# Whole token blocks per core, in four programs chosen by core number, for a transformer layer on eight cores

## What was changed

The tokens are shared out by whole blocks. The table OWN gives 9, 9, 7 and 7 blocks to the four cores of a sequence, and the program is emitted four times, each under a test of the core's number on every engine. A core's program loads, normalises and projects keys and values only up to its own last block: 20, 16, 28 and 32 blocks. A unit is now one own block with 4 heads, and its tiles run from the diagonal block down to block 0, two key blocks at a time; the mask is added on the diagonal block alone, as four matmuls of 128 columns. Query, gate and up projections take the own blocks in chunks of 3, 3 and 3 (384 columns each) or 4 and 3 (512 and 384). Dense and down projections go over output columns in nine pieces, of which two are 256 wide, with the last two or three pieces taken block by block. The ring has 12 slots in the programs with 9 blocks and 16 in the others, the buffers are placed anew for each program, own blocks are stored straight from the transposed tile, and residual and outputs move in smaller pieces. The diff, cut to its core:

```diff
-UNITS = [(kv, g) for kv in range(KVH) for g in range(NG - 1, -1, -1)]
-TILES = [(u, kv, g, t) for u, (kv, g) in enumerate(UNITS) for t in range(2 + 2 * g)]
...
+OWN = [
+    [19, 0, 18, 1, 17, 3, 16, 4, 5],
+    [15, 7, 14, 8, 13, 9, 12, 10, 11],
+    [27, 26, 25, 24, 23, 22, 21],
+    [31, 30, 2, 29, 28, 6, 20],
+]
+COLW = [512] * 6 + [256, 256, 512]
+COLO = [512 * c for c in range(6)] + [3072, 3328, 3584]
+CHUNK0 = [8 * c for c in range(6)] + [48, 52, 56]
+PER = [4] * 6 + [8, 8, 4]
...
+        self.NP = NP = len(own)
+        self.NK = max(own) + 1
+        self.NG = self.NK // 4
+        assert self.NK % 4 == 0 and own[0] == self.NK - 1
+        self.big = big = NP > 8
+        self.qch = [3, 3, 3] if big else [4, 3]
+        self.fch = [3, 3, 3] if big else [4, 3]
...
+        self.units = [(kv, p) for kv in range(KVH) for p in range(NP)]
+        self.NU = len(self.units)
+        self.tiles = []
+        self.tile0 = [0]
+        for u, (kv, p) in enumerate(self.units):
+            n = (own[p] + 2) // 2
+            self.tiles += [(u, kv, p, t) for t in range(n)]
+            self.tile0.append(self.tile0[-1] + n)
+        self.NT = len(self.tiles)
+        self.steps = self.tile0[NP]
...
+    def slot_of(self, p):
+        return self.NP - 1 - p
...
-            kv, half, h = k // 8, (1 if k % 8 < 4 else 0), k % 4
+            kc, h = k // 4, k % 4
+            kv, c = kc // R.nch, kc % R.nch
             bank = 6 if (k < 4 and k % 2 == 0) else 7
+            w = R.qch[c]
+            lo = NP - R.q0[c] - w
             if i == 0:
                 t.wait_ge(s_wq[h], 16 * (kv + 1))
-                if k == 0:
-                    t.wait_ge(s_xt[1], 16)
-                if k == 4:
-                    t.wait_ge(s_xt[0], 16)
+                if kv == 0 and h == 0:
+                    t.wait_ge(s_xt[c], 16)
                 if k in (2, 3):
                     t.wait_ge(s_qev, k - 1)
                 elif k >= 4:
                     t.wait_ge(s_qev, k)
-            mm = t.matmul(pp[:, bank, :], wq[:, h, i, :],
-                          xto[:, 16 * half:16 * half + 16, 32 * i:32 * (i + 1)],
+            mm = t.matmul(pp[:, bank, 0:128 * w], wq[:, h, i, :], xto[:, lo:lo + w, 128 * i:128 * (i + 1)],
...
+            u, kv, p, tt = R.tiles[n]
+            b = own[p]
+            c = max(c for c in range(R.nch) if R.q0[c] <= p)
+            qs = M.q[:, (kv * R.nch + c) % 3, R.q0[c] + R.qch[c] - 1 - p, :]
             if tt == 0:
-                t.wait_ge(s_qev, 8 * kv + (4 if g >= 4 else 8))
+                t.wait_ge(s_qev, 4 * (kv * R.nch + c + 1))
             if n >= 2:
                 t.wait_ge(s_exp, n - 1)
             else:
                 t.wait_ge(s_ev, 16 * NG)
             b0 = 2 * (n % 2)
-            def key(kb):
-                return ksl[:, kb // 4, 128 * kpos(kb):128 * (kpos(kb) + 1)]
+            ka, kb = b - 2 * tt, b - 2 * tt - 1
...
+                mm = t.matmul(pp[:, b0, :], key(ka), qs, start=True, stop=False, skip_group_check=True)
+                for h in range(4):
+                    mm = t.matmul(pp[:, b0, 128 * h:128 * (h + 1)], idsb, shut, start=False, stop=(h == 3),
+                                  skip_group_check=True)
             else:
-                ka, kb = 4 * g - 1 - 2 * (tt - 2), 4 * g - 2 - 2 * (tt - 2)
-                if g == NG - 1 and ka % 4 == 3:
-                    t.wait_ge(s_kv[ka // 4], 32 * (kv + 1))
-                t.matmul(pp[:, b0, :], key(ka), qs, start=True, stop=True, skip_group_check=True)
+                mm = t.matmul(pp[:, b0, :], key(ka), qs, start=True, stop=True, skip_group_check=True)
+            if kb >= 0:
                 mm = t.matmul(pp[:, b0 + 1, :], key(kb), qs, start=True, stop=True, skip_group_check=True)
...
+            ka, kb = b - 2 * tt, b - 2 * tt - 1
+            mm = t.matmul(pvb, vsl[:, ka, :], ex[:, 0:512], start=(tt == 0), stop=(ka == 0), skip_group_check=True)
+            if kb >= 0:
+                mm = t.matmul(pvb, vsl[:, kb, :], ex[:, 512:1024], start=False, stop=(kb == 0), skip_group_check=True)
...
+        def dense_matmul(c, p, i, bank):
+            n = CHUNK0[c] + i // PER[c]
+            w = COLW[c]
+            j = i % PER[c]
+            return t.matmul(pp[:, bank, 0:w], attn[:, R.head(i), 128 * p:128 * (p + 1)],
+                            M.ring[:, n % NR, w * j:w * (j + 1)], start=(i == 0), stop=(i == IC - 1),
+                            skip_group_check=True)
...
+        for c in R.pre:
+            for gi in range(R.nf):
+                mine = range(R.f0[gi], R.f0[gi] + R.fch[gi])
...
+        for aa, (p, c) in enumerate(R.tseq):
+            bank = aa % 6
...
+        for z, (m, c) in enumerate(R.zs):
+            tok = slice(128 * R.f0[c], 128 * (R.f0[c] + R.fch[c]))
+            w = 128 * R.fch[c]
...
+                    mm = t.matmul(pp[:, bank, 0:w], M.slabs[:, slab, i, :], attn[:, i, tok],
...
+            elif tt >= 2:
                 v.wait_ge(s_add, n_add)
-                v.tensor_tensor(ac[:, 0, :], ac[:, 0, :], ac[:, 1, :], ALU.add).then_inc(s_add, 1)
+                v.tensor_tensor(both, both, ex.rearrange("p (a c) -> p a c", a=2), ALU.add).then_inc(s_add, 1)
...
+        for b in range(NK):
...
-            sy.wait_ge(s_own, b + 1)
-            sy.dma_start(XNO[b], ownst.rearrange("p i t -> p (i t)")).then_inc(s_ownst, 16)
+            if b not in own:
+                return
+            sy.wait_ge(s_te, 4 * (b + 1))
+            sy.dma_start(XNO[R.slot_of(own.index(b))], xnt[:, R.xslot(b), :, :].rearrange("p i t -> p (i t)")).then_inc(
+                s_own[R.xslot(b)], 16)
...
+    roles = [Role(own) for own in OWN]
+    mems = [Mem(R, f"_{r}") for r, R in enumerate(roles)]
     with nc.Block() as block:
         @block.tensor
         def _(t):
-            tensor_program(t)
+            place = t.snap(t.partition_id() & 3)
+            for r in range(4):
+                with t.If(place == r):
+                    tensor_program(t, roles[r], mems[r])
...
+    batches = [np.ascontiguousarray(x[b].reshape(NBLK, 128, D)) for b in range(2)]
+    return [dict(xb=batches[core // 4], **shared) for core in range(8)]
...
+        y = np.asarray(results[core]["yout"]).reshape(NPMAX, 128, D)
+        for p, b in enumerate(OWN[core % 4]):
+            out[core // 4, b] = y[p]
...
```

More of the change, by code:

```diff
@@ L453, in tensor_program @@
                 scores(n + 1)
-            for x in range(done, fill_until(n)):
+            for x in range(done, R.fill(n)):
                 query_matmul(x)
-            done = fill_until(n)
+            done = R.fill(n)
             weigh(n)
-            if u_next < len(UNITS) and last_tile(u_next) + 3 == n:
+            if u_next < NU and R.tstep[u_next] <= n:
                 total(u_next)
                 u_next += 1
-        def dense_matmul(c, pos, i, bank):
-            n = 8 * c + i // 4
-            blk = NPOS - 1 - pos
-            return t.matmul(pp[:, bank, :], attn[:, i, 128 * blk:128 * (blk + 1)],
-                            ring[:, n % 16, i % 4, :], start=(i == 0), stop=(i == IC - 1), skip_group_check=True)
@@ L476, in tensor_program @@
-                    for p4 in range(4):
-                        pos = 4 * half + p4
-                        a = 8 * c + pos
+                        t.wait_ge(s_att, NU - NP + mine[-1] + 1)
+                    for p in mine:
+                        a = a0 + p - mine[0]
                         if i == 0:
-                            if c == 0 and half == 0:
+                            if a >= 8:
+                                t.wait_ge(s_de, a - 7)
+                            elif a == 0:
@@ L553, in tensor_program @@
                 mm.then_inc(s_up if part else s_gt, 1)
[L555 to L571 removed]
+                owed = R.lastz[m] == z
@@ new lines, in down_matmul @@
+        def down_matmul(c, p, i, bank):
+            j = CHUNK0[c] + i // PER[c]
+            w = COLW[c]
+            k = i % PER[c]
+            return t.matmul(pp[:, bank, 0:w], M.x4[i][:, 128 * p:128 * (p + 1)],
+                            M.ring[:, (192 + j) % NR, w * k:w * (k + 1)], start=(i == 0), stop=(i == IC - 1),
+                            skip_group_check=True)
+        off = 6 if R.NZ % 3 == 0 else 2
+        a = 0
+        for c in range(7):
+            for gi in range(R.nf):
+                mine = range(R.f0[gi], R.f0[gi] + R.fch[gi])
+                a0 = a
+                for i in range(IC):
+                    if gi == 0 and i % PER[c] == 0:
+                        j = CHUNK0[c] + i // PER[c]
+                        t.wait_ge(s_rg[(192 + j) % NR], R.loads[192 + j])
+                    if c == 0 and i == IC - 1:
+                        t.wait_ge(s_x4, R.NZ - R.nf + gi + 1)
+                    for p in mine:
+                        a = a0 + p - mine[0]
+                        bank = (a + off) % 8
@@ L603, in scalar_program @@
-    def scalar_program(s):
+                        elif owed:
```

(204 more changed lines are left out.)

1009 lines of the change are left out of this document (477 added, 532 removed).

## What the kernel has to compute

```python
# x: (2, 4096, 4096) float32; 32 query heads, 8 key/value heads, head size 128
def _L0_attn_ref(q, w_qkv, w_dense):
    qkv = q @ w_qkv.T                          # 4096 query, 1024 key, 1024 value columns
    scores = jnp.einsum('bskgd,btkd->bkgst', qh, kh) * scale
    scores = jnp.where(causal, scores, jnp.finfo(scores.dtype).min)
    probs = jax.nn.softmax(scores, axis=-1)
    attn = jnp.einsum('bkgst,btkd->bskgd', probs, vh)
    return attn.reshape(Bq, Sq, 4096) @ w_dense.T

def _L0_ffn_ref(x, w12, b12, w3, b3):
    x1, x2 = jnp.split(x @ w12.T + b12, 2, axis=-1)    # w12: (8192, 4096)
    return (jax.nn.silu(x1) * x2) @ w3.T + b3

x = x + _layernorm(_L0_attn_ref(_layernorm(x), w_qkv, w_dense))
x = x + _layernorm(_L0_ffn_ref(_layernorm(x), w12, b12, w3, b3))
```

## The kernel as it stood

| | |
|---|---|
| median of 3 runs | 4085.24 us (3798.6 to 4195.03) |
| profiled execution: its own span, slowest core | 3796.9 us |
| spans of the 8 cores in it | 3789.6 to 3796.9 us |
| mean granted TensorE clock, 8 cores | 0.993 to 0.996 |
| PE busy | 3690.2 us, 97% |
| DVE / ACT / POOL busy | 1313.4 / 1079.6 / 304.0 us |
| chain that ended last, share of PE | 91% |
| read from HBM / written | 488.77 MB / 50.33 MB |

### One profiled run, no edit

One profiled execution on the slowest core, in us unless ns is written; L12 is line 12 of the kernel. 1 busy time (PEld: TensorE's weight loads), 2 busy tenths in 40 slices (PEclk: granted clock), 3 DMA queues, 4 the chain that ended last, 5 costly groups with the idle time before them and its releaser, 6 DMA issues.

```text
span 3796.9 us, 48508 instructions; the slowest of 8 cores (3789.6 to 3796.9 us)
## 1 busy us (share of the span) xinstructions
PE 3690.2 (97%) x18304; PEld 1721.7 (45%) x18304; DVE 1313.4 (35%) x1576; ACT 1079.6 (28%) x1333; POOL 304.0 (8%) x428
## 2 busy tenths in 40 slices
PE   6899999999999999999989999999999999999998
PEld 3344444444444444444434444444444444444443
DVE  3132322321077777777781013700000000012125
ACT  2122222222177777777770001310000000000003
POOL 1000000000011111111120010100000000000000
PEclk9999999999999999999999999999999999999999
DMA  9732322333532223322226464774344443445357
GB/s 204 166 118 94 117 92 71 117 108 84 146 56 54 51 43 62 62 51 44 49 43 103 78 105 89 150 133 88 68 80 76 76 80 68 88 75 91 68 99 233
DMA packets 129298, 349.30 MB, mean 92 GB/s; under 512 B 44080, under 2 KB 68784, under 8 KB 106544
## 3 DMA queue, kind: packets, MB, share of 16 engines
q0 software_dynamic: 38016, 192.95, 29.9%
q1 hardware_dynamic: 91056, 153.25, 12.7%
HBM read 488.77 MB, written 50.33 MB: 142 GB/s over the span
## 4 chain that ended last, share of the span: by engine, by line
PE 91%; DMA 3%; ACT 2%; DVE 2%; issue 1%; POOL 0%; another core or an unknown queue 0%; SPq 0%; ACTq 0%; DVEq 0%; POOLq 0%
PE pp L549 23%; PE pp L465 11%; PE pp L368 11%; PE pp L311 11%; PE pp L558 11%; PE pp L298 10%; PE pp L434 2%; PE pp L435 2%; PE pp L409 2%; PE pp L408 2%; PE pp L282 2%; DMA xs<-xb 2%; ACT pex L686 1%; ACT q L662 1%; DMA XNO<-ownst 1%
## 5 line engine op out<-in xcount | busy, mean ns | idle before, releaser
L549 PE MATMUL pp<-attn,slabs 128*128 128x512 bf16 x4096 | 887.7, 380 | 3.7 <-DMA slabs<-wgd 3.7
L686 ACT ACTIVATE pex<-pp,bsb 128x1024 bf16<-128x1024 f32 (+1 forms) x576 | 594.0, 1041 | 228.7 <-PE pp L409 133.1
L549 PEld LDWEIGHTS pp<-attn,slabs 128*128 128x128 bf16 x4096 | 400.8, 98 | 486.7 <-issue 6.8
L368 PE MATMUL pp<-xto,wq 128*128 128x512 bf16 x2048 | 531.7, 379 | 19.5 <-ACT q L662 19.5
L820 DVE TENSOR_TENSOR acc<-acc,pex 128x1024 f32<-128x1024 f32 x392 | 480.2, 1225 | 129.7 <-ACT pex L686 117.9
L311 PE MATMUL pp<-xnt,wk 128*128 128x512 bf16 x2048 | 449.0, 380 | 0.0
L465 PE MATMUL pp<-ring,attn 128*128 128x512 bf16 x2048 | 446.4, 379 | 0.0
L558 PE MATMUL pp<-ring,x 128*128 128x512 bf16 x2048 | 442.2, 379 | 0.0
L298 PE MATMUL pp<-wv,xnt 128*128 128x512 bf16 x1792 | 400.5, 379 | 0.0
L878 DVE SCALAR_TENSOR_TENSOR x<-pp,bsb,silst 128x512 bf16<-128x512 f32 x64 | 48.0, 751 | 827.3 <-PE pp L549 827.3
L558 PEld LDWEIGHTS pp<-ring,x 128*128 128x128 bf16 x2048 | 200.4, 98 | 241.6
(11 more groups left out here) (89 smaller groups left out, 2221.7 us busy)
## 6 DMA issues: line engine op xcount, KB each, us to landing
xs<-xb SPq DMA_DIRECT2D x64, 1024.0 KB, 9.7
slabs<-wgd POOLq DMA_DIRECT2D x64, 1024.0 KB, 8.0
wq<-wqd POOLq DMA_DIRECT2D x32, 1024.0 KB, 10.8
ring<-wdd POOLq DMA_DIRECT2D x64, 512.0 KB, 5.9
ring<-w3d POOLq DMA_DIRECT2D x64, 512.0 KB, 5.9
yout<-oqr SPq DMA_DIRECT2D x28, 512.0 KB, 5.7
wv<-wvd POOLq DMA_DIRECT2D x16, 512.0 KB, 28.7
wk<-wkd POOLq DMA_DIRECT2D x8, 1024.0 KB, 64.1
```

What stands on the lines that cost most here:

```text
L368: mm = t.matmul(pp[:, bank, :], wq[:, h, i, :], xto[:, 16 * half:16 * half + 16, 32 * i:32 * (i + 1)], start=(i == 0), stop=(i == IC - 1))
L549: mm = t.matmul(pp[:, bank, :], slabs[:, s % 8, i, :], attn[:, i, tok], start=(i == 0), stop=(i == IC - 1))
L686: s.activation(pex[:, n % 3, 0:w], src[:, 0:w], AF.Exp, bias=bsb[:, SHIFT_COL:SHIFT_COL + 1]).then_inc(s_exp, 1)
```

## A guess before measuring

The prediction took TensorE's matmul work on the busiest core as the bound. Keys and values, attention, and dense, gate and down summed to 3512 to 3574 us by program; with 15 to 20 us added it forecast 3590 us, between 3550 and 3680.

## Measured

The kernel now needs 4.2% less time.

The changed kernel takes 3640.07 us (median of 5 runs, 3636.41 to 4298.56). The ratio to the kernel before is 0.9578 (95% interval 0.9556 to 0.9599), so it is faster by 4.2%. Against 4085.24 us the forecast of 3590 us is 12% less, and against the profiled 3796.9 us it is 5.5% less.

A forecast was written before the change was run, and what follows sets the result against it.

The forecast's parts named there:

- 1005 + 990 + 1574 = 3569 us: Core with 7 blocks up to block 31: keys and values 1005, attention 990, dense, gate and down 1574 us.
- 15 to 20 us on top: Whole kernel: 15 to 20 us added for more and narrower matmuls, tighter layer-norm hand-overs and the branch.
- tighter hand-overs: Layer-norm hand-overs, tighter with 10 us of TensorE work a block; one part of the added 15 to 20 us.
- TensorE bounds the kernel: Whole kernel: TensorE busy for 3690.2 of 3796.9 us, so matmul work on the busiest core counts; 0.217 us per 512 columns.
- Keys and values, 29.1 us a block after a start of 190: Keys and values: 32, 28, 20 and 16 blocks would take 1005, 889, 656 and 539 us.
- The programs are within 2% of each other: Sums of the four programs: 3574, 3512, 3529 and 3569 us, so little is lost to imbalance.
- Attention 900, 955, 1066 and 990 us on cores 0 to 3: Attention: counted matmuls, with queries at 9/8 or 7/8 of 444 us, plus the idle 34 us.
- the load that was forecast: Attention, program up to block 27: VectorE perhaps 900 and ScalarE 850 of 1066 us, both below TensorE.
- the 20 us of idle time in these stages: Dense, gate and down: about 20 us idle within 1796 us, scaled with the whole by 9/8 or 7/8.
- The rest of the stages behind attention: Dense, gate and down: 458 + 882 + 456 = 1796 us before, 2018 us with 9 blocks or 1574 with 7.
- The branch, part of an allowance of 15 to 20 us: Branch to each core's program: its cost included in the 15 to 20 us added, with no separate size.
- The way to a loss: Four programs: weight streams and clocks fall apart, TensorE waits for ring slots or gets less clock, 3880 us; slower: 0.03.

## Afterwards

### Why the prediction was right in its direction and too low by 50 us

The main cause of the outcome is shown by the stages of the slowest core. A core that owns 7 blocks of 128 tokens (896) in place of 1024 tokens has 7/8 of the work in the dense, gate and down projections, and TensorE bounds these: up to the last down matmul they took 1791.7 us on core 3 before and 1571.1 after, 220.6 less. The core with keys and values up to block 31 saves nothing elsewhere. What cut the gain to 162 us on that core is attention, 31.8 us longer, and the end after the last matmul, 26.9 us longer. On core 0, with 9 blocks up to block 19, these projections up to the last matmul grow by 235.5 us and the keys and values shrink by 368.8, attention by 90.6; its end grows by 50.5.

The step that failed is the size of what was added to the counted columns. All terms were taken from an execution of 3796.9 us, against which 3590 us is 5.5% less, and 4.2% came. For core 3 the prediction had 1005 + 990 + 1574 = 3569 us and 15 to 20 us on top for narrower matmuls, tighter hand-overs and the branch. The core took 3634.5 us, 65 more than the sum: nothing in keys and values, 28 in attention and 38 in the stages behind it, 26.9 of these at the end alone.

Point by point:

- **TensorE bounds the kernel, so columns of matmuls can be counted.** Right. Dense, gate and down up to the last matmul came to 1571.1 us for 7 blocks, 7/8 of 1791.7 is 1567.7; for 9 blocks to 2021.7, 9/8 of 1786.2 is 2009.5. The gate and up matmuls of 384 and 512 columns cost no more than their columns: 777.6 us for 4096, where 7/8 of 887.7 is 776.7.
- **Keys and values, 29.1 us a block after a start of 190.** The prediction said 1005, 656, 539 and 889 us for cores 3, 0, 1 and 2, and the first query matmul came at 1004.8, 634.8, 522.2 and 874.8. Core 3's number is right by luck, through two errors that cancel: its first load was issued 17 us later than before, and stalls of about that size were gone. Up to 100 us TensorE stood 20 us longer than before, and the 18.9 us that it stood between 100 and 200 us before were gone. With the tests of the core number turned round, so that core 3 started early too, its first query matmul came at 983.4 us. The stall of before has a cause that a run shows: four stores through one buffer held the load of x block 4 back until 91 us, and TensorE stood for 16 us between 100 and 150. With that load moved ahead of the stores in the kernel before, TensorE did not stand in that stretch and the kernel was faster by 0.29%; 9.7 us of idle time came up behind it.
- **The programs are within 2% of each other.** Right: 3571.7 to 3634.5 us on cores 0 to 3, 3567.5 to 3636.0 on all eight.
- **Attention 900, 955, 1066 and 990 us on cores 0 to 3.** 895.7 and 954.3 us on cores 0 and 1 are close; 1112.9 and 1018.1 on cores 2 and 3 are 47 and 28 more, so the term is mis-sized where a core has most key blocks. The prediction was columns at 0.217 us for 512, and 34 us idle. On core 3 the idle time was 42.9 us, 9 more. The other 19 us are in TensorE's busy time, 975.2 us against 956.5 by columns. The same price was 8 us short in the kernel before (944.4 against 952.4), and the change added 11. ScalarE and VectorE had about the load that was forecast (on core 2, 860.8 and 896.2 us against 850 and 900). But ScalarE, busy for 76% of the stage on core 3, is still waited for, tile by tile: with the exponential taken of half the columns, attention there took 985.2 us, 33 less, 24 of them idle time and 9 busy time, and TensorE's stops for ScalarE fell from 36.5 to 7.4 us. They were 30.3 us in the kernel before, so most of them are not due to the change. A likely reason that cores 2 and 3 suffer most, which no run separates, is that a full tile has four matmuls of attention, 4 x 0.217 = 0.87 us, against 1.09 us of exponential, and that fewer query matmuls are left to fill the gap. By the counts of columns these are 2.8 matmuls of 512 a tile on core 3 and 2.5 on core 2, against 3.6 before and 6.0 on core 0.
- **The end.** The prediction kept the 20 us of idle time in these stages as they were, the 14 us after the last matmul among them, and had the tighter hand-overs only in its allowance. The end took 40.5 us. In the last part of the down projection, taken block by block, TensorE's share per block fell from 13.8 to 10.4 us. Before, the work that follows (bias and statistics, normalising, residual, stores) kept pace, one block every 13.9 us; after, a block came out every 14.8 us, 4.4 us more than TensorE takes, which makes 26 us over the six steps from the first block to the last. With 1024 columns left for that part, as before, and outputs in four pieces in place of five, the end was back at 13.8 us on core 3 and its span 3610.8 us in place of 3634.5. With five slots in place of three for finished outputs, and the columns as in the changed kernel, the end was 27.0 us: half of the excess is the wait for stores, and behind it waits of 14 us for loads of the residual came up. A store of 416 KB took 4.3 us from issue to landing on core 3, with 0.4 us of issue.
- **The rest of the stages behind attention, 11 us more than forecast.** The prediction cut attention at 2001 us in the kernel before, while the first dense matmul started at 1991.6. These 9.4 us of dense work were in no term of its sum, as attention was priced anew by its own matmuls; 7/8 of them are 8 us. Where the other 2 to 3 us went, no run shows.
- **The branch, part of an allowance of 15 to 20 us.** Under-read, but what it costs in the whole is open. With the tests in the order 0, 1, 2, 3 core 3 issues its first transfer at 18.2 us, against 1.1 before; with the order turned round at 2.8 us, and its keys-and-values stage ends 21.4 us sooner. But the programs that then lie behind its own cost it 10.3 us after the last issue, and another 8 went in between, in an output stage with longer waits for stores, so the span fell by 2 us only. A kernel with one program and no branch, all cores with 7 blocks up to block 31, was as slow as the one with four (0.9572 against 0.9578). The Trainium skill (Runtime: NRT & Kernel Launch, "Instruction fetch mechanics") says that a taken branch outside the two pages at hand forces a fetch before execution goes on. That the first issue took 3.66, 2.07 and 4.32 us on the cores that skip one, two and three programs, and 0.39 on core 0, which skips none, fits that; what exactly the skipping consists of, no run here shows.
- **The way to a loss (weight streams and clocks falling apart).** Didn't come: 3.5 us of waiting for the gate weights on core 3 (3.7 before), granted clock 0.987 to 0.993 on all cores.

What stays open: how the 8 us between the last matmul and the last store come about when the tests are turned round. Stores land later there (5.5 us against 4.3), and more cores end close together, but no run separates the two. Nor does a run separate the smaller share of columns from the fifth output piece at the end. What the branch costs by itself isn't measured: without it the first query matmul came 12 us earlier and the whole was no faster, but all cores then had the heaviest program.

### What to carry to other kernels

When work is scaled down on the bottleneck engine, check every hand-over where another engine or a store was just level with it: the follower's work per block stays as it is, and the backlog comes out at the end, where nothing covers it. Take the idle time of a stage as something to be worked out anew, and cut a stage at the first instruction of the next one, so that no work falls between two terms. Shared work can be evened out over cores by unequal shares of two kinds (here tokens against keys), and counting columns on TensorE was enough to level four programs within 2%. A late start is worth looking at only together with what stands waiting behind it; measure it by the stage that it delays, not by the first instruction.

### What the runs showed of the hardware

- Skipping long programs is not free and has two prices. Ahead of a core's own program, the three skipped ones delayed SyncE's first issue by 3.1, 6.1 and 6.4 us. Behind it, the time from the last issue to the end was 3.2 us with none skipped, 7.3 with one, 10.0 with two and 13.5 with three; with no branch at all it was 3.0.
- A start that was 17 us later left the end of the keys-and-values stage where it was (1004.8 against 1005.3 us), since 18.9 us of stalls between 100 and 200 us had gone.
- An engine that is busy for 76% of a stage can still hold up the one that bounds it: with half of the exponential, ScalarE's busy time in attention fell from 769.5 to 528.0 us and the stage from 1018.1 to 985.2.
- Eight cores on one program were no quicker than on four different ones: the gate stage took 788 to 794 us in place of 785 (core 3), at the same count of matmuls. All eight then had the heaviest program.
